# Plain fp32 products of unrounded operands for the first two chunks of a three-part language-model layer, with the weights' low parts made later

## The edit

For chunks 0 and 1 the products of the token stage (`expand`, `correct`), the heads and the local mix become plain fp32 products of the unsplit operands and the raw weights. The splits of these operands go: for each of the two chunks 2 of the base rows, 2 of the masked values, 2 of the normed rows and 2 of the convolved rows. The low parts of these four weights overwrite the raw weights, so they are made after chunk 1's last use of them; chunks 2 and 3 use the split products as before. The order of the calls on all engines is also changed, up to the last chunk, and on GpSimd the domain gathers of chunk 2 go ahead of its row gathers.

```diff
-            v.baseT_hi, v.baseT_lo = v.conv2_r, v.conv_r
+            v.baseT, v.baseT_hi, v.baseT_lo = v.conv2, v.conv2_r, v.conv_r
+            v.x = v.hnT[:, :, HALO:]
...
+        TOKEN_FULL, QKV_FULL, LOCAL_FULL = (0, 1), (0, 1), (0, 1)
...
+        def split_before(c, in_full):
+
+            return len([i for i in range(c + 1) if i not in in_full])
...
-                nc.scalar.activation(A[c].baseT_hi[:, m, :], APS[c][m][:, :], ACT.Copy).then_inc(baseT_ok, 1)
+                dst = A[c].baseT if c in TOKEN_FULL else A[c].baseT_hi
+                nc.scalar.activation(dst[:, m, :], APS[c][m][:, :], ACT.Copy).then_inc(baseT_ok, 1)
...
-                nc.scalar.activation(A[c].x_hi[:, m, :], APS[c][m][:, :], ACT.Copy, scale=col(V_NORM1 + m)).then_inc(hn_hi_ok, 1)
+                if c not in QKV_FULL:
+                    nc.scalar.activation(A[c].x_hi[:, m, :], APS[c][m][:, :], ACT.Copy, scale=col(V_NORM1 + m)).then_inc(hn_hi_ok, 1)
                 nc.scalar.activation(A[c].hnT[:, m, HALO:], APS[c][m][:, :], ACT.Copy, scale=col(V_NORM1 + m)).then_inc(hnT_ok, 1)
...
+                if c in QKV_FULL:
+                    act.wait_ge(q_ps, 2 * c + 2)
...
-            high_part(wexp_hi, wexp_raw, ld_exp, exp_hi_ok)
             high_part(wproj_hi, wproj_raw, ld_proj, proj_hi_ok)
             token_in(0, 0)
             token_in(0, 1)
             domain_rows(0)
-            masked_split(0, 0)
-            masked_split(0, 1)
             token_in(1, 0)
             token_in(1, 1)
-            high_part(wqkv_hi, wqkv_raw, ld_qkv, qkv_hi_ok)
-            high_part(wpw_hi, wpw_raw, ld_pw, pw_hi_ok)
             domain_rows(1)
...
+            def exp_low_part():
+                dve.wait_ge(exp_ps, 2 * len(TOKEN_FULL))
+                low_part(wexp_lo, wexp_raw, wexp_hi, exp_hi_ok, exp_lo_ok)
+
+            def proj_low_part():
+                dve.wait_ge(corr_ps, 2 * len(TOKEN_FULL))
+                low_part(wproj_lo, wproj_raw, wproj_hi, proj_hi_ok, proj_lo_ok)
+
+            def qkv_low_part():
+                for used in (k_ps, v_ps, q_ps):
+                    dve.wait_ge(used, 2 * len(QKV_FULL))
+                low_part(wqkv_lo, wqkv_raw, wqkv_hi, qkv_hi_ok, qkv_lo_ok)
+
+            def pw_low_part():
+                dve.wait_ge(local_ps, 2 * len(LOCAL_FULL))
+                low_part(wpw_lo, wpw_raw, wpw_hi, pw_hi_ok, pw_lo_ok)
...
-            low_part(wproj_lo, wproj_raw, wproj_hi, proj_hi_ok, proj_lo_ok)
             doms(0)
-            low_part(wexp_lo, wexp_raw, wexp_hi, exp_hi_ok, exp_lo_ok)
-            token_lo(0, 0)
-            token_lo(0, 1)
             mask(0, 0)
             mask(0, 1)
-            masked_split(0, 0)
-            masked_split(0, 1)
-            token_lo(1, 0)
-            token_lo(1, 1)
             token_add(0, 0)
             token_stats(0, 0)
+            doms(1)
             token_add(0, 1)
             token_stats(0, 1)
             token_sums(0)
             token_squares(0)
             token_variance(0)
             token_eps(0)
-            doms(1)
-            low_part(wqkv_lo, wqkv_raw, wqkv_hi, qkv_hi_ok, qkv_lo_ok)
+            mask(1, 0)
             token_norm(0, 0)
             token_norm(0, 1)
-            mask(1, 0)
+            token_y(0, 0)
             mask(1, 1)
-            low_part(wpw_lo, wpw_raw, wpw_hi, pw_hi_ok, pw_lo_ok)
-            norm_split(0, 0)
             dve.wait_ge(zeroed, 3)
             conv_first(0, 0)
-            norm_split(0, 1)
-            masked_split(1, 0)
-            masked_split(1, 1)
             conv_first(0, 1)
             conv_tap(0, 1, 0)
             conv_tap(0, 1, 1)
             conv_tap(0, 2, 0)
+            conv_tap(0, 2, 1)
+            conv_tap(0, 3, 0)
+            conv_tap(0, 3, 1)
             token_add(1, 0)
-            conv_tap(0, 2, 1)
             token_add(1, 1)
             token_stats(1, 0)
             token_stats(1, 1)
-            keys(0, 0)
             token_sums(1)
             token_squares(1)
-            conv_tap(0, 3, 0)
-            conv_tap(0, 3, 1)
             token_variance(1)
-            keys(0, 1)
+            keys(0, 0)
             token_eps(1)
             dve.wait_ge(decay_ok, 1)
...
             def expand(c, m):
-                pe.wait_ge(baseT_lo_ok, 2 * c + 2)
+                if c in TOKEN_FULL:
+                    pe.wait_ge(baseT_ok, 2 * c + 2)
+                    product(APS[c][m], wexp_raw, m, A[c].baseT, KD, exp_ps)
+                    return
+                pe.wait_ge(baseT_lo_ok, 2 * split_before(c, TOKEN_FULL))
                 split_product(APS[c][m], wexp_hi, wexp_lo, m * P, A[c].baseT_hi, A[c].baseT_lo).then_inc(exp_ps, 1)
 
             def correct(c, i):
-                pe.wait_ge(masked_lo_ok, 2 * c + 2)
-                parts = ((A[c].masked_hi, wproj_lo), (A[c].masked_lo, wproj_hi), (A[c].masked_hi, wproj_hi))
+                if c in TOKEN_FULL:
+                    pe.wait_ge(masked_ok, 2 * c + 2)
+                    parts = ((A[c].masked, wproj_raw),)
+                else:
+                    pe.wait_ge(masked_lo_ok, 2 * split_before(c, TOKEN_FULL))
+                    parts = ((A[c].masked_hi, wproj_lo), (A[c].masked_lo, wproj_hi), (A[c].masked_hi, wproj_hi))
                 for t in (2 * i, 2 * i + 1):
                     for p, (x, w) in enumerate(parts):
                         for k in range(KD):
                             mm = nc.tensor.matmul(APS[c][i][:, (t % 2) * D:(t % 2 + 1) * D], x[:, k, t * P:(t + 1) * P],
-                                                  w[:, k, :], start=(p == 0 and k == 0), stop=(p == 2 and k == KD - 1))
+                                                  w[:, k, :], start=(p == 0 and k == 0), stop=(p == len(parts) - 1 and k == KD - 1))
                 mm.then_inc(corr_ps, 1)
...
+            def heads(ps, c, m, done):
+                if c in QKV_FULL:
+                    pe.wait_ge(hnT_ok, 2 * c + 2)
+                    product(ps, wqkv_raw, m, A[c].x, KD, done)
+                else:
+                    pe.wait_ge(hn_lo_ok, 2 * split_before(c, QKV_FULL))
+                    split_product(ps, wqkv_hi, wqkv_lo, m * P, A[c].x_hi, A[c].x_lo).then_inc(done, 1)
+
             def k_heads(c, m):
-                pe.wait_ge(hn_lo_ok, 2 * c + 2)
                 pe.wait_ge(dom_rows_ok, c + 1)
                 if c >= 2:
                     pe.wait_ge(mixed_ok, 2 * BEFORE[c] + 2)
-                split_product(APS[c][2 + m], wqkv_hi, wqkv_lo, (KD + m) * P, A[c].x_hi, A[c].x_lo).then_inc(k_ps, 1)
+                heads(APS[c][2 + m], c, KD + m, k_ps)
 
             def v_heads(c, m):
-                pe.wait_ge(hn_lo_ok, 2 * c + 2)
-                split_product(APS[c][m], wqkv_hi, wqkv_lo, (2 * KD + m) * P, A[c].x_hi, A[c].x_lo).then_inc(v_ps, 1)
+                heads(APS[c][m], c, 2 * KD + m, v_ps)
 
             def q_heads(c, m):
                 pe.wait_ge(kk_ok, 2 * c + m + 1)
-                split_product(APS[c][2 + m], wqkv_hi, wqkv_lo, m * P, A[c].x_hi, A[c].x_lo).then_inc(q_ps, 1)
+                heads(APS[c][2 + m], c, m, q_ps)
 
             def local_mix(c, m):
-                pe.wait_ge(sconv_lo_ok, 2 * c + 2)
                 pe.wait_ge(vv_ok, 2 * c + m + 1)
+                if c in LOCAL_FULL:
+                    pe.wait_ge(sconv_ok, 2 * c + 2)
+                    product(APS[c][m], wpw_raw, m, A[c].sconv, KD, local_ps)
+                    return
+                pe.wait_ge(sconv_lo_ok, 2 * split_before(c, LOCAL_FULL))
                 split_product(APS[c][m], wpw_hi, wpw_lo, m * P, A[c].sconv_hi, A[c].sconv_lo).then_inc(local_ps, 1)
...
             pe.wait_ge(ident16_ok, 1)
-            domains(0)
             token_in(0, 0)
             token_in(0, 1)
-            pe.wait_ge(exp_lo_ok, 1)
+            domains(0)
+            pe.wait_ge(ld_exp, 16)
             expand(0, 0)
             expand(0, 1)
             token_in(1, 0)
             token_in(1, 1)
-            pe.wait_ge(proj_lo_ok, 1)
+            pe.wait_ge(ld_proj, 16)
             correct(0, 0)
             correct(0, 1)
+            domains(1)
             expand(1, 0)
             expand(1, 1)
-            domains(1)
             norm_in(0, 0)
             norm_in(0, 1)
-            pe.wait_ge(qkv_lo_ok, 1)
-            k_heads(0, 0)
             correct(1, 0)
             correct(1, 1)
+            pe.wait_ge(ld_qkv, 16)
+            k_heads(0, 0)
             k_heads(0, 1)
             v_heads(0, 0)
-            v_heads(0, 1)
             q_heads(0, 0)
             q_heads(0, 1)
+            v_heads(0, 1)
+            pe.wait_ge(ld_pw, 16)
+            local_mix(0, 0)
             norm_in(1, 0)
             norm_in(1, 1)
             pe.wait_ge(ld_attn, 80)
             head_sums(0)
+            v_heads(1, 0)
+            v_heads(1, 1)
+            head_scales(0, 0)
+            head_scales(0, 1)
+            local_mix(0, 1)
             k_heads(1, 0)
             k_heads(1, 1)
-            v_heads(1, 0)
```

(200 more changed lines are left out.)

466 lines of the change are left out of this document (206 added, 260 removed).

## The computation

```python
base = emb_table[token_ids]                                  # token stage, 2 x 1024 tokens, width 256
out = base
for d in range(8):                                           # 8 domains, 32 wide each
    mask = (domain_map[token_ids] == d)[..., None]
    out = out + 0.1 * ((base @ W_exp[d].T) @ W_proj[d].T) * mask
y = layernorm(out)

h = rmsnorm(y, norm1_w)                                      # attention stage
local = silu(causal_depthwise_conv4(h) + conv_b) @ pw_w.T    # "local mix"
q, k, v = split(h @ qkv_w.T)                                 # "heads"
q, k = elu(q) + 1, elu(k) + 1
kv_run, k_run = decay_scan(k * v, decay), decay_scan(k, decay)   # along the sequence
o = q * kv_run / max(sum_over_head(q * k_run), 1e-6)
g = sigmoid(o @ out_gate_w.T + out_gate_b)
attn = (g * o + (1 - g) * v) @ out_proj_w.T
gmix = sigmoid(concat(local, attn) @ gate_w.T)
z = y + gmix * local + (1 - gmix) * attn
h2 = rmsnorm(z, norm2_w)
h1 = out + z + (silu(h2 @ w1.T) * (h2 @ w2.T)) @ w3.T        # inner width 704

n = layernorm(h1)                                            # feed-forward stage, width 1024, rounded to 1/256
u = round256(n @ ffn_w1 + ffn_b1)
u = round256(piecewise_linear_gelu(u))
result = h1 + round256(u @ ffn_w2 + ffn_b2)
```

## Where the time went without the edit

| | before |
|---|---|
| median of 3 runs (lowest to highest) | 417.75 us (415.5 to 418.32) |
| profiled execution, its own time / span | 416.58 us / 414.5 us |
| TensorE (PE) busy | 379.7 us, 92% |
| VectorE (DVE) busy | 344.0 us, 83% |
| ScalarE (ACT) busy | 218.4 us, 53% |
| PE busy in 0 to 60 us / in 60 to 160 us | 33.15 us / 98.1 us |
| DVE busy in 0 to 60 us / in 60 to 160 us | 38.67 us / 91.55 us |
| mean of one VectorE subtraction `ax_lo<-hnT,ax_hi`, 128 x 512 | 692 ns |
| mean of one ScalarE copy `ax_hi<-pa`, 128 x 512 | 688 ns |

### Profiler output for the unedited kernel

One profiled execution on the slowest core, in us unless ns is written; L12 is line 12 of the kernel. 1 busy time (PEld: TensorE's weight loads), 2 busy tenths in 40 slices (PEclk: granted clock), 3 DMA queues, 4 the chain that ended last, 5 costly groups with the idle time before them and its releaser, 6 DMA issues.

```text
span 414.5 us, 5220 instructions
## 1 busy us (share of the span) xinstructions
PE 379.7 (92%) x1840; PEld 296.9 (72%) x1840; DVE 344.0 (83%) x647; ACT 218.4 (53%) x354; POOL 53.2 (13%) x51
## 2 busy tenths in 40 slices
PE   0484969999999899999999999999999999999994
PEld 0363767655678788766887888875788887888883
DVE  2189897999998889999987789998866547899996
ACT  3134455573343449686342459853434149948850
POOL 6721271000102710000001010000001000010000
PEclk9996968999999999999999999999999999999999
DMA  2394010002000100000010000000010000000002
GB/s 72 95 365 170 0 51 0 2 0 102 2 0 2 38 14 1 0 2 0 0 53 0 2 0 2 0 3 0 0 51 2 2 0 1 2 0 1 2 1 101
DMA packets 4905, 11.77 MB, mean 28 GB/s; under 512 B 1552, under 2 KB 1936, under 8 KB 4496
## 3 DMA queue, kind: packets, MB, share of 16 engines
q1 hardware_dynamic: 3600, 9.34, 6.0%
q0 software_dynamic: 1280, 2.11, 1.8%
HBM read 9.35 MB, written 2.10 MB: 28 GB/s over the span
## 4 chain that ended last, share of the span: by engine, by line
PE 80%; DVE 8%; POOL 4%; ACT 3%; issue 2%; DMA 1%; ACTq 0%; DVEq 0%
PE pf L1894 18%; PE pa L1894 14%; PE pf L2064 10%; PE pa L1986 5%; PE pa L1887 5%; PE pa L2064 3%; PE pf L2040 3%; PE pa L1900 2%; PE pf L2041 2%; PE pf L2042 2%; PE pf L2044 2%; PE pf L1887 2%; POOL rs L407 2%; PE pa L1927 2%; PE pa L1959 2%
## 5 line engine op out<-in xcount | busy, mean ns | idle before, releaser
L2064 PE MATMUL pf<-wf,ring 128*128 128x256 f32 x192 | 44.0, 380 | 0.0
L2064 PEld LDWEIGHTS pf<-wf,ring 128*128 128x128 f32 x192 | 36.1, 190 | 6.3 <-issue 1.3
L413 POOL TENSOR_TENSOR msz<-msz,vecs 128x4 f32<-128x4 f32 x4 | 5.4, 1352 | 158.9 <-ACT msz L539 158.9
L556 ACT ACTIVATE sact<-pf 128x512 f32<-128x512 f32 (+1 forms) x18 | 10.7, 597 | 27.6 <-PE pf L1894 27.6
L2040 PE MATMUL pf<-w_lo,ring_r 128*128 128x256 f32 x72 | 22.8, 316 | 1.1 <-DVE ring_r L1205 1.0
L1894 PE MATMUL pf<-fx_hi,wup_lo 128*128 128x512 f32 x66 | 21.3, 404 | 0.2 <-DVE ring L1199 0.2
L1894 PE MATMUL pf<-fx_hi,wup_hi 128*128 128x512 f32 x66 | 20.8, 395 | 0.0
L1894 PE MATMUL pf<-fx_lo,wup_hi 128*128 128x512 f32 x66 | 20.7, 395 | 0.0
L572 ACT ACTIVATE ring_i<-pf,b 128x512 int32<-128x512 f32 x24 | 16.2, 684 | 7.9 <-PE pf L1894 7.1
L2041 PE MATMUL pf<-w_hi,ring_r 128*128 128x256 f32 x72 | 20.2, 280 | 0.0
L2042 PE MATMUL pf<-w_hi,ring_r 128*128 128x256 f32 x72 | 20.1, 279 | 0.0
(11 more groups left out here) (309 smaller groups left out, 1083.7 us busy)
## 6 DMA issues: line engine op xcount, KB each, us to landing
out<-resid SPq DMA_DIRECT2D x8, 256.0 KB, 2.0
wup_lo_raw<-w_up SPq DMA_DIRECT2D x1, 1408.0 KB, 8.5
wf_lo_raw<-w_f SPq DMA_DIRECT2D x1, 1024.0 KB, 11.9
wf<-w_f SPq DMA_DIRECT2D x1, 1024.0 KB, 4.8
wqkv_lo_raw<-w_qkv SPq DMA_DIRECT2D x1, 768.0 KB, 4.3
w_lo_raw<-w SPq DMA_DIRECT2D x1, 768.0 KB, 10.0
wmix<-w_mix SPq DMA_DIRECT2D x1, 512.0 KB, 5.6
wexp_lo_raw<-w_exp SPq DMA_DIRECT2D x1, 256.0 KB, 2.7
```

The source lines that it names most:

```text
L2064: mm = nc.tensor.matmul(FPS[c][t // 2][:, (t % 2) * D:(t % 2 + 1) * D], F[c].hq[:, g % 4, t * P:(t + 1) * P], wf2[:, g, :], start=(g == 0 ...
```

## Forecast, written ahead of the run

TensorE's work was taken to set the end from about 60 us on, with waits on VectorE and ScalarE before. 7 + 7.5 - 8.1 gave a gain of 6.4 us: 417.75 to 411.3, predicted 411 us, range 405.5 to 415.5.

## Measured

Run time went down by 1.3%.

| | before | after |
|---|---|---|
| median (lowest to highest), 8 runs each | 418.03 us (415.5 to 419.27) | 413.18 us (410.96 to 414.74) |
| ratio, 95% interval | | 0.9873 (0.985 to 0.9897), 5.3 us less |
| profiled execution, its own time / span | 416.58 / 414.5 us | 411.94 / 409.8 us |
| TensorE busy / idle in the span | 379.7 / 34.8 us | 381.6 / 28.2 us |
| VectorE busy | 344.0 us | 335.9 us |

Both profiled executions are 1.2 to 1.5 us quicker than their medians, so they can be held against each other. TensorE has 1.9 us more busy time and 6.6 us less idle time.

The account below looks back on a forecast made before the run.

Parts of the forecast that it names:

- 7 us of waits: TensorE's idle gaps ahead of correct(0), chunk 0's heads and both chunks' transposes, plus the first copy-and-subtract pair: 7 us saved.
- 7.5 of clock: Some 16 us between 35 and 66 us ran at half clock, costing about 7.5 us; shorter gaps should mostly prevent it.
- 8.1 of longer passes: Plain products lengthen TensorE's work: 6.9 us for 20 products, about 1.2 for the four halves of correct, 8.1 in all.
- nothing for the late order: Behind 120 us the new orders find hardly any idle TensorE time to remove, so no gain was added.
- the forecast's own prices: Three products at half clock took 7.03 us, 2.34 each, against 1.38 each at full clock.
- this filling: correct(1) now fills TensorE's gap ahead of chunk 0's heads; counted within the 7 us saved.
- the forecast's price of 0.34 us each: A plain product takes 1.72 us, a split one 1.38: 0.34 us more for each of 20 (expand, heads, local).
- The 11 us that the forecast took off VectorE: 16 subtractions of 0.69 us leave VectorE, over 90% busy behind 60 us, making room for the later low parts.

## Afterwards

### Why the forecast of a small gain held, and which of its terms did not

The forecast was 411 us (405.5 to 415.5), faster; measured were 413.18 us, 5.3 us less than before by the ratio (0.9873). The direction, the range and the main cause held. The sum was 7 us of waits plus 7.5 of clock less 8.1 of longer passes, and nothing for the late order. The clock was near with 5.6 us; the passes, the waits and the late order missed, and their errors mostly cancelled: that the total came so near is in part luck.

**The main cause: TensorE's clock stays up, because its early gaps are closed.** In the kernel before, TensorE stood idle for 2.6 and 2.9 us within 31 to 38 us, and for 2.8 and 1.4 us within 50 to 57 us. Behind both pairs the granted clock was 0.50 (1.2 GHz instead of 2.4), in 36 to 40 us and in 56 to 64 us. In the kernel after one gap of 1.8 us is left and the clock is full throughout these stretches. The page "TensorE: Matmul & The Clock Gate" of the Trainium skill says in its part "What's actually happening": "the default state is throttled, and activity releases the throttle". The traces here agree: 0.50 behind the idle pairs, and 1.00 again in 44 to 48 us, after TensorE had been busy from 37.9 us on.

That the clock counts was shown by filling the gaps of the kernel before with 41 useless matmuls into an unused PSUM bank. The clock stayed at 1.00 and the kernel took 412.63 us, ratio 0.9867 (0.9818 to 0.9917). That is 5.6 us less, against the 7.5 us of the forecast for this term. The slow clock had reached the rest of the kernel through VectorE, which waited 1.30, 1.72 and 1.31 us for TensorE's results between 41 and 71 us; with the gaps filled these waits are gone. The 7.5 us were too much by the forecast's own prices: a product takes 2.34 us at half clock and 1.38 at full, so even 16 us of half clock are worth 6.6, and TensorE was busy in only some 13.5 of them (37.9 to 41.8 and 56.2 to 65.8 us), which gives an estimate of 5.5 us, close to what was measured.

How much of the change's own gain is the clock's is less sure. If filling the gaps is worth as much there, half to three quarters of what the early part won is the clock's: 3.7 of 7.3 us at the first feed-forward matmul in the profiled runs, or 5.6 of 7.5 us by the ratios of the runs with filled gaps and with the late order put back. And once VectorE sets the pace, a fall costs less. In an execution with the change's early order (only chunk 3's norm was moved, far behind) the clock fell to 0.67 in 36 to 40 us and 16 matmul records took 1.7 us longer than in the kernel after. The first feed-forward matmul came 1.1 us later, and 0.6 us of that had been lost ahead of the fall.

**It takes both halves of the change to close the gaps.** With the plain products alone, in the order of before, the kernel took 418.53 us (ratio 1.0022, 0.9996 to 1.0048): gaps of 2.3 and 1.0 us remained and the clock still fell to 0.50. With the order of after alone, and the split products, it took 423.79 us (ratio 1.0138, 1.009 to 1.0185), with waits of 3.8 and 3.7 us for VectorE; in its profiled execution 2.1 us were lost by the first feed-forward matmul and 5.5 us behind it, in the late order. Other places for the splits might lose less. Without splits the token correction of chunk 1 is ready early enough to stand ahead of the heads of chunk 0, and only the new order puts it there. The forecast did name this filling. It did not say that nothing would be won without it.

**The step that failed: adding up TensorE's time.** The forecast charged 8.1 us for the longer passes of the plain products and credited 7 us of waits, as if every microsecond of TensorE reached the end. As bookkeeping this came near: TensorE was idle for 6.6 us less and busy for 1.9 us more. As cause and effect it did not hold. With all 20 plain products of 128 x 512 made as short as split ones, which takes out 6.9 us by the forecast's price of 0.34 us each, the kernel took 413.38 us (ratio 0.9874), no less than the change as it stands (0.9873). The first matmul of the feed-forward part of chunk 0 started at 109.83 us instead of 109.96; an early fall of the clock in that execution can account for at most 1.3 us of the missing gain. From 40 to 80 us VectorE is busy in 39.3 of 40 us in the kernel after; a shorter product mostly makes TensorE wait for it. So most of the 8.1 us cost nothing, and the 7 us of waits were not a gain of their own either: beside the 5.6 us of the clock some 1.9 of the 7.5 us are left for the shorter waits, a remainder and not a measurement. This belongs to the new order. In the order of before VectorE waited up to 4.2 us for TensorE, and plain products made the kernel no faster, though two of TensorE's waits were 0.3 and 1.9 us shorter: there the passes were not hidden.

The prices themselves were right: eight recorded pieces, which are two plain products, take 3.43 us in the trace before, 1.72 us a product, and 3.44 us from start to start in the trace after (60.30 to 63.74 us). The page "FP8 and Floating Point Precision" of the Trainium skill, section "TensorE Precision Notes", counts four passes for a true FP32 matmul; the trace agrees roughly, with 0.86 us for one 128 x 512 plain matmul against 0.23 us for an fp32r one. The 11 us that the forecast took off VectorE came out as 8.1 us of its busy time (344.0 to 335.9).

**The term that was missing: the new late order costs 2.2 us.** The forecast gave the orders behind 120 us nothing, because there was hardly any TensorE idle time to remove. It did not ask whether the new order could add some. It does: in 200 to 260 us TensorE is busy for 57.24 us after, against 59.70 before, with new waits of 1.85, 0.43 and 0.34 us. With the late part put back into the order of before (from about 150 us on) the kernel took 409.41 us, ratio 0.982 (0.9794 to 0.9846): 7.5 us won instead of 5.3. The profiled executions, cut at the first feed-forward matmul of chunk 0, say the same:

| kernel | late order | first `up` matmul, us | from there to the end of the span, us |
|---|---|---|---|
| before | before | 117.28 | 297.2 |
| before, gaps filled | before | 113.61 | 297.1 |
| plain products, order of before | before | 117.71 | 297.8 |
| after, late order of before | before | 110.01 | 297.1 |
| after | after | 109.96 | 299.8 |
| after, chunk 3's norm moved | after, but for two calls | 111.07 | 299.1 |
| after, short passes | after | 109.83 | 302.7 |
| split products, order of after | after | 119.41 | 302.7 |

The last two lost some 3 us more, and in both the clock fell behind a wait of 1.86 us, at 222 and at 232 us, to 0.62 and 0.61 in 4 us. So the late order cost 2.6 to 2.7 us where the clock stayed up, and 5.5 where it fell as well.

Which calls of the late order cost it is not settled. The longest wait stands behind VectorE's `token_norm(3)`, which waits for GpSimd's power and holds up `up_gate(1, 3)`. Moving those two calls behind the gates gave 412.6 us (ratio 0.9897, 0.9871 to 0.9924), no gain over the change, and a wait of 1.31 us at the transposes of chunk 3 instead; the late part was 0.7 of the 2.7 us shorter.

In sum: the early part won 7.3 us in the profiled runs (forecast 6.4), half or more of it by the clock, and the late order gave back 2 to 3.

### What to carry to other kernels

Look at the granted clock before adding up TensorE's gaps and passes: here most of what two pairs of short gaps cost came behind them, and 41 useless matmuls in the gaps of the old kernel, an edit of a few lines, won 5.6 us, where the whole rewrite won 5.3. Don't add a longer operation and a removed wait on the same engine as two terms; ask first which engine ends the wait, here VectorE in the new order. When a change reorders lists far beyond the place it is about, compare one common instruction halfway and another at the end: a gain that shrinks between them is a second change, which can be undone alone.

### What the runs showed of the hardware

- **The same gap did and did not lower the clock.** Ahead of the same transposes TensorE stood idle for 1.83 us in the kernel after and for 1.84 us in the kernel with chunk 3's norm moved. In the first profiled run the clock stayed at 1.00. In the second it was 0.67 in 36 to 40 us, and the 16 matmul records behind the gap took 5.41 us instead of 3.72. It is so with the late wait too: behind 1.85 us near 222 us the clock was 1.00 in the kernel after, and behind 1.86 us it was 0.62 with short passes and 0.61 with split products in the order of after. The executions of the kernel after have mean granted clocks from 0.990 to 0.999 and times from 410.96 to 414.74 us; the four at 0.990 are all at 413.19 us or above. The same part of the clock-gate page of the Trainium skill says that the observation runs freely and doesn't start with the kernel. That would fit such a spread; the runs here show only the spread.
- **The first matmuls are slow though the clock column says 1.00.** The first plain products of chunk 0 took 4.69 us, the same work on chunk 1 3.65 us, both in stretches whose granted clock the profile gives as 1.00. The very first 8 transposes took 1.94 us, as long as the 1.97 us that 8 transposes took where the column does show a fall (with split products in the order of after, 0.50 in 36 to 40 us); at 1.00 they take 1.09. So TensorE probably starts at the low level and the column does not show it; nothing else here confirms that.
